# Cross-attention and 4-bit FFN: context and weights handed over in turned layouts too

**Trace summary.** One profiled execution on the slowest core, in us unless ns is written; L12 is line 12 of the kernel. 1 busy time (PEld: TensorE's weight loads), 2 busy tenths in 40 slices (PEclk: granted clock), 3 DMA queues, 4 the chain that ended last, 5 costly groups with the idle time before them and its releaser, 6 DMA issues.

```text
span 1579.6 us, 24199 instructions
## 1 busy us (share of the span) xinstructions
PE 1515.5 (96%) x7388; PEld 1156.8 (73%) x7388; DVE 1300.3 (82%) x2157; ACT 1043.7 (66%) x1686; POOL 827.2 (52%) x689
## 2 busy tenths in 40 slices
PE   5688999999999999999999999999999999999987
PEld 4455777777777777778777777777777787777765
DVE  6878888888888888888888898888889888888963
ACT  4357776666777666677766667766667776666742
POOL 3445555555455555545555554555555555555540
PEclk9999999999999999999999999999999999999988
DMA  3110111111101111110111111111111111111000
GB/s 115 34 40 27 39 43 51 42 53 53 40 27 53 41 52 53 42 48 30 53 40 53 53 40 41 39 53 40 53 53 40 40 40 53 40 53 53 14 33 35
DMA packets 23958, 71.13 MB, mean 45 GB/s; under 512 B 3712, under 2 KB 7296, under 8 KB 23936
## 3 DMA queue, kind: packets, MB, share of 16 engines
q1 hardware_dynamic: 22208, 69.28, 12.6%
q10 hardware_dynamic: 1728, 1.57, 0.3%
HBM read 54.07 MB, written 16.78 MB: 45 GB/s over the span
## 4 chain that ended last, share of the span: by engine, by line
PE 89%; DVE 5%; ACT 2%; issue 2%; POOL 1%; DMA 0%; SPq 0%; DVEq 0%
PE ob L396 13%; PE yb L236 7%; PE yb L238 7%; PE yb L237 7%; PE tb L349 7%; PE tb L340 7%; PE ob L236 4%; PE kl L236 4%; PE kl L238 4%; PE ob L238 4%; PE kl L237 4%; PE ob L237 4%; PE ql L236 3%; PE ql L238 3%; PE ql L237 3%; PE tb L357 3%
## 5 line engine op out<-in xcount | busy, mean ns | idle before, releaser
L879 POOL TENSOR_TENSOR qs<-qs,q_rz 128x512 f32<-128x512 f32 x256 | 267.6, 1045 | 398.2 <-DVE q_rz L721 397.3
L535 ACT ACTIVATE qs<-qs 128x512 f32<-128x512 f32 x256 | 162.6, 635 | 228.2 <-DVE qs L711 227.4
L530 ACT CAST qT_hi<-tb 128x512 fp32r<-128x512 f32 x256 | 150.5, 588 | 157.6 <-PE tb L340 157.6
L396 PE MATMUL ob<-kT,cT 128*128 128x512 f32 x512 | 240.3, 593 | 0.9 <-ACT o L564 0.9
L236 PE MATMUL yb<-wT_hi,xT_hi 128*128 128x512 f32 x504 | 221.3, 439 | 1.3 <-DVE x1b L751 0.8
L238 PE MATMUL yb<-wT_hi,xT_lo 128*128 128x512 f32 x504 | 201.3, 399 | 0.0
L237 PE MATMUL yb<-wT_lo,xT_hi 128*128 128x512 f32 x504 | 199.7, 396 | 0.0
L711 DVE TENSOR_TENSOR qs<-ql,q_max 128x512 f32<-128x512 f32 x256 | 176.4, 689 | 0.0
L717 DVE TENSOR_REDUCE q_rz<-qs 128x8 f32<-128x512 f32 x256 | 172.6, 674 | 3.7 <-ACT qs L535 2.6
L726 DVE TENSOR_TENSOR qT_lo<-tb,qT_hi 128x512 fp32r<-128x512 f32 x256 | 171.6, 670 | 4.6 <-ACT qT_hi L530 4.6
L706 DVE TENSOR_REDUCE q_max<-ql 128x8 f32<-128x512 f32 x256 | 174.0, 680 | 0.0
(11 more groups left out here) (113 smaller groups left out, 3517.8 us busy)
## 6 DMA issues: line engine op xcount, KB each, us to landing
cx<-in_ctx_dram SPq DMA_DIRECT2D x32, 512.0 KB, 3.2
xa<-in_x_dram SPq DMA_DIRECT2D x32, 512.0 KB, 3.3
xr<-in_x_dram SPq DMA_DIRECT2D x32, 512.0 KB, 3.2
out_dram<-x1b SPq DMA_DIRECT2D x32, 512.0 KB, 2.6
xr<-in_L_ffn_weight_q_dram ACTq DMA_DIRECT2D x12, 128.0 KB, 2.1
bias_bc<-in_L_ffn_bias_dram SPq DMA_DIRECT2D x1, 512.0 KB, 6.0
xr<-in_L_ffn_weight_q_dram SPq DMA_DIRECT2D x4, 128.0 KB, 6.5
kT<-in_L_xattn_Wk_dram SPq DMA_DIRECT2D x1, 256.0 KB, 2.9
```

Of the source, the lines that this page charges most:

```text
L396: mm = pe.matmul(ob[:], cT[:, c, :], kT[:, c, :], start=(c == 0), stop=(c == NC - 1))
L535: nc.scalar.activation(qs[:, i % 4, :], qs[:, i % 4, :], ACT.Exp).then_inc(q_exp, 1)
L879: nc.gpsimd.tensor_tensor(v, v, q_rz[:, i % 4, :].unsqueeze(2).to_broadcast([P, HEADS, DH]), ALU.mult).then_inc(q_scaled, 1)
```

**Old kernel.**

| | before |
|---|---|
| median of three runs | 1581.8 us |
| profiled execution, span | 1579.6 us |
| PE busy | 1515.5 us (96%) |
| VectorE (DVE) busy | 1300.3 us (82%) |
| ScalarE (ACT) busy | 1043.7 us (66%) |
| GpSimd (POOL) busy | 827.2 us (52%) |
| PE busy in 0 to 100 us | 63.4 us |
| PE busy in 700 to 747 us | 47.0 of 47.0 us, granted clock 1.00 |
| DMA, mean over the span | 45 GB/s |

**Computes.**

```python
# x, ctx: (32, 128, 1024) f32; Wq, Wk, Wv: (512, 128); Wo: (128, 512); 8 heads of 64
def _L0_xattn_ref(q, k, v, Wq, Wk, Wv, Wo, bo, g):
    qh = jnp.einsum('bcn,oc->bon', q, Wq).reshape(b, HEADS, DIM_HEAD, -1)
    kh = jnp.einsum('bcn,oc->bon', k, Wk).reshape(b, HEADS, DIM_HEAD, -1)
    vh = jnp.einsum('bcn,oc->bon', v, Wv).reshape(b, HEADS, DIM_HEAD, -1)
    qh = jax.nn.softmax(qh, axis=-2) * SCALE
    kh = jax.nn.softmax(kh, axis=-1)
    context = jnp.einsum('bhdn,bhen->bhde', kh, vh)
    out = jnp.einsum('bhde,bhdn->bhen', context, qh).reshape(b, HIDDEN, -1)
    out = jnp.einsum('bcn,oc->bon', out, Wo) + bo[None, :, None]
    norm = jnp.maximum(jnp.sqrt(jnp.sum(out * out, axis=1, keepdims=True)), 1e-12)
    return out / norm * g * np.sqrt(DIM)

def _dequantize_4bit(weight_q4, weight_scale):     # groups of 64 weights share a scale
    low = weight_q4 & 15
    high = weight_q4 >> 4 & 15
    q8 = jnp.stack([low, high], axis=-1).reshape(weight_q4.shape[0], -1)
    return q8 / 15.0 * (2.0 * weight_scale) - weight_scale

x = x + _L0_xattn_ref(_layernorm(x), ctx, ctx, Wq, Wk, Wv, Wo, bo, g)
x = x + jnp.einsum('bsi,oi->bso', _layernorm(x), w) + bias     # w: (1024, 1024) dequantized
```

**Patch.** The host hands over transposed copies of the context, of three attention weights, of the packed FFN weight and of its scales, beside the original context. The turned context `cT` is loaded by DMA once a batch, after the product that reads the old one. The packed weight is loaded with its input dimension on partitions, and the scales are spread over 32 partitions each by DMA. A unit is now a mask, `(w - 7.5) * scale` in one operation on VectorE, a copy on ScalarE and a subtraction on GpSimd. As low and high nibbles land on separate units, the second layernorm writes its columns in the order even, odd within each 256.

```diff
-    [("qT", 3), ("cT", 0), ("kT", 2), ("kT", 3)],
-    [("qT", 4), ("cT", 1), ("kT", 4), ("kT", 5)],
+    [("qT", 3), ("kT", 2), ("kT", 3)],
+    [("qT", 4), ("kT", 4), ("kT", 5)],
...
+        def load_pair(eng, v):
+            k, o = v // 2, slice(v % 2 * HALF, (v % 2 + 1) * HALF)
+            eng.dma_start(q4_i[v % 2], q4_t[k * P:(k + 1) * P, o]).then_inc(q4_loaded[v % 2], 16)
+            for gg in range(4):
+                eng.dma_start(w_s[v % 2][32 * gg:32 * (gg + 1), :],
+                              scale_t[4 * k + gg:4 * k + gg + 1, o].to_broadcast([32, HALF])).then_inc(q4_loaded[v % 2], 16)
...
 # sync engine, before the loop
-            for k, w in ((1, wk), (3, wo), (0, wq), (2, wv)):
+            sp.dma_start(cx[:], c_d[0:P, :]).then_inc(ctx_loaded, 16)
+            for k, w in ((1, wk_t), (0, wq_t), (2, wv), (3, wo_t)):
...
-            sp.dma_start(cx[:], c_d[0:P, :]).then_inc(ctx_loaded, 16)
-            sp.dma_start(w_s, scale_d).then_inc(small_loaded, 16)
+            sp.dma_start(xa[:], x_d[0:P, :]).then_inc(x_loaded, 16)
+            for v in range(2):
+                load_pair(sp, v)
+            sp.dma_start(cT[:], ct_d[0:N, :].rearrange("(c p) k -> p c k", p=P)).then_inc(ct_loaded, 16)
             sp.dma_start(bo_c[:], bo.rearrange("(c o) -> c o", o=1)).then_inc(small_loaded, 16)
             sp.dma_start(g_c[:], g.rearrange("a c o -> (a c) o")).then_inc(small_loaded, 16)
             sp.dma_start(bias_bc[:], f_bias.rearrange("(a n) -> a n", a=1).to_broadcast([P, OUT])).then_inc(small_loaded, 16)
-            sp.dma_start(xa[:], x_d[0:P, :]).then_inc(x_loaded, 16)
-            for u in range(4):
-                load_unit(sp, u)
 # sync engine, iteration t
+                    until(sp, m_ready, m_done)
+                    sp.dma_start(cT[:], ct_d[bass.ds(value((t + 1) * N), N), :].rearrange("(c p) k -> p c k", p=P)
+                                 ).then_inc(ct_loaded, 16)
 # TensorE
-            for which, bank in ((1, ql[1]), (3, ob), (0, ql[0])):
-                pe.wait_ge(raw_loaded[which], 16)
-                for j in range(JC):
-                    mm = pe.transpose(bank[:, j * P:(j + 1) * P], raw[:, which, j * P:(j + 1) * P], ident[:])
-                mm.then_inc(raw_turned, 1)
...
-                    for u in units_of(t, i):
-                        pe.wait_ge(w_ready, u + 1)
-                        bank = bank_for("wT", u)
-                        for c in range(4):
-                            mm = pe.transpose(bank[:, c * P:(c + 1) * P], w_f[u % 2][:, c * P:(c + 1) * P], ident[:])
-                        mm.then_inc(turned["wT"], 1)
...
-                        if i > 4 and keys:
-                            wait(pe, ctx_loaded, 16, t, 1, 16)
-                            turn_rows("cT", cx, (i - 5,))
 # ScalarE
-                def copy_c(half):
...
+                        act.wait_ge(w_ready, u + 1)
+                        nc.scalar.copy(wT_hi[w_at(u)], w_f[u % 2]).then_inc(wT_hi_done, 1)
+                        if u % 2 == 1 and u + 4 < UNITS + 1:
+                            load_pair(act, u // 2 + 2)
 # VectorE
-            dve.wait_ge(small_loaded, 64)
+            dve.wait_ge(small_loaded, 48)
...
+                dve.wait_ge(q4_loaded[v % 2], 80 * (v // 2 + 1))
+                until(dve, wT_lo_done, u - 1)
+                if u % 2 == 0:
+                    nc.vector.tensor_scalar(w_i[0], q4_i[v % 2], 15, None, ALU.bitwise_and).then_inc(w_bits, 1)
+                else:
+                    nc.vector.tensor_scalar(w_i[1], q4_i[v % 2], 4, 15, ALU.logical_shift_right,
+                                            ALU.bitwise_and).then_inc(w_bits, 1)
...
+                nc.vector.scalar_tensor_tensor(out=w_f[u % 2], in0=w_i[u % 2], scalar=-7.5, in1=w_s[u // 2 % 2],
+                                               op0=ALU.add, op1=ALU.mult).then_inc(w_ready, 1)
...
-                        nc.vector.tensor_scalar(nrm[:], xr[:], mv2[:, 0:1], rs2[:], ALU.subtract, ALU.mult
-                                                ).then_inc(xn1_done, 1)
+                        nc.vector.tensor_scalar(nrm[:].rearrange("p (k e r) -> p k e r", k=4, e=2),
+                                                xr[:].rearrange("p (k r e) -> p k e r", k=4, e=2),
+                                                mv2[:, 0:1], rs2[:], ALU.subtract, ALU.mult).then_inc(xn1_done, 1)
 # GpSimd
-            pool.wait_ge(small_loaded, 64)
+            pool.wait_ge(small_loaded, 48)
+            def step(v):
+                pool.wait_ge(q4_loaded[v % 2], 80 * (v // 2 + 1))
+                nc.gpsimd.tensor_scalar(w_s[v % 2], w_s[v % 2], W_STEP, None, ALU.mult).then_inc(w_step, 1)
+            def lo_w(u):
+                pool.wait_ge(wT_hi_done, u + 1)
+                nc.gpsimd.tensor_tensor(wT_lo[w_at(u)], w_f[u % 2], wT_hi[w_at(u)], ALU.subtract).then_inc(wT_lo_done, 1)
```

More of the change, by code:

```diff
@@ L42 @@
 NORM_MIN = 1e-12
+W_STEP = 2.0 / 15.0
 SLOTS = NC
@@ L52 @@
     [("qT", 2), ("kT", 0), ("kT", 1)],
-    [("qT", 3), ("cT", 0), ("kT", 2), ("kT", 3)],
-    [("qT", 4), ("cT", 1), ("kT", 4), ("kT", 5)],
+    [("qT", 3), ("kT", 2), ("kT", 3)],
+    [("qT", 4), ("kT", 4), ("kT", 5)],
     [("qT", 5), ("kT", 6), ("kT", 7)],
 ]
-PER = {"qT": 8, "ss": 2, "kT": 8, "cT": 2, "xT": 2, "wT": 1}
+PER = {"qT": 8, "ss": 2, "kT": 8, "xT": 2}
 UNITS = 2 * OUT // P
@@ L71, in t_delay @@
 def t_delay(what, n):
-    return {"qT": 0 if n < 6 else -1, "ss": -1, "kT": 1, "cT": 1, "xT": -2, "wT": 0}[what]
+    return {"qT": 0 if n < 6 else -1, "ss": -1, "kT": 1, "xT": -2}[what]
 def t_jobs(t):
@@ L78, in t_jobs, with build @@
     for i, slot in enumerate(T_ORDER):
-        here = [("wT", u) for u in units_of(t, i)] + list(slot)
-        jobs += [(w, n) for w, n in here
-                 if t is None or w == "wT" or 0 <= t + t_delay(w, n) < B]
+        jobs += [(w, n) for w, n in slot if t is None or 0 <= t + t_delay(w, n) < B]
     return jobs
-def build(nc, x, ctx_in, wq, wk, wv, wo, bo, g, w_q4, w_scale, f_bias, out):
+def build(nc, x, ctx_in, ctx_t, wq_t, wk_t, wv, wo_t, bo, g, q4_t, scale_t, f_bias, out):
     x_d = x.rearrange("b c n -> (b c) n")
@@ L88, in build @@
     out_d = out.rearrange("b c n -> (b c) n")
-    q4_d = w_q4.rearrange("(a p g) j -> a p (g j)", p=P, g=NG)
-    scale_d = w_scale.rearrange("(a p g) o -> p a (g o)", p=P, g=NG)
+    ct_d = ctx_t.rearrange("b n c -> (b n) c")
     with ExitStack() as stack:
@@ L145, in build @@
         raw = kT
[L146 to L150, removed]
+        q4_i = [xr[:, HALF * k:HALF * (k + 1)].bitcast(I32) for k in range(2)]
+        w_s = [x1b[:, HALF * k:HALF * (k + 1)] for k in range(2)]
+        w_i = [nrm[:, HALF * k:HALF * (k + 1)].bitcast(I32) for k in range(2)]
+        w_f = [nrm[:, HALF * k:HALF * (k + 1)] for k in range(2)]
         ones_f = sq[:, 0:P]
@@ L162, in build @@
         raw_loaded, small_loaded = [sem(f"raw_loaded{k}") for k in range(4)], sem("small_loaded")
[L163 to L167, removed]
+        q4_loaded, ct_loaded = [sem(f"q4_loaded{k}") for k in range(2)], sem("ct_loaded")
+        ones_set, ident_set, raw_copied = sem("ones_set"), sem("ident_set"), sem("raw_copied")
+        p_ready, p_copied, smalls_set, s_gneg = sem("p_ready"), sem("p_copied"), sem("smalls_set"), sem("s_gneg")
+        whi_set, w_bits, w_ready, wT_hi_done, wT_lo_done, w_step = sem("whi_set"), sem("w_bits"), sem("w_ready"), sem("wT_hi_done"), sem("wT_lo_done"), sem("w_step")
         q_logits, k_logits, m_ready, a_ready = sem("q_logits"), sem("k_logits"), sem("m_ready"), sem("a_ready")
@@ L229, in pipeline, with w_at @@
                 iteration(t)
-        def load_unit(eng, u):
-            at = slice(256 * (u % 2), 256 * (u % 2) + 256)
-            eng.dma_start(q4_i[u % 4], q4_d[u // 2, :, at]).then_inc(q4_loaded[u % 4], 16)
+        def w_at(u):
+            k, half, odd = u // 4, u // 2 % 2, u % 2
+            return (slice(None), 2 * k + odd, slice(half * HALF, (half + 1) * HALF))
+        def load_pair(eng, v):
[4 more added lines that the diff above has]
+                              scale_t[4 * k + gg:4 * k + gg + 1, o].to_broadcast([32, HALF])).then_inc(q4_loaded[v % 2], 16)
         def three_passes(pe, dst, w_hi, w_lo, m_hi, m_lo, start, stop):
@@ L244, in _ @@
         def _(sp):
-            for k, w in ((1, wk), (3, wo), (0, wq), (2, wv)):
-                if k == 3:
+            sp.dma_start(cx[:], c_d[0:P, :]).then_inc(ctx_loaded, 16)
+            for k, w in ((1, wk_t), (0, wq_t), (2, wv), (3, wo_t)):
+                if k < 2:
                     sp.dma_start(raw[:, k, :], w).then_inc(raw_loaded[k], 16)
@@ L265, in iteration @@
                 row = {d: value((t + d) * P) for d in (1, -1, 2, -2) if live(t, d)}
-                x_free, x1_used, c_turned, done = (value(v) for v in (2 * t + 2, t - 1, 2 * t + 4, 2 * t - 2))
+                x_free, x1_used, c_split, m_done, done = (value(v) for v in (2 * t + 2, t - 1, t + 2, t + 1, 2 * t - 2))
```

(85 more changed lines are left out.)

**Effect.** New time over old: 1.002, so close to no change.

The changed kernel takes 1584.89 us (median of 20 runs, 1581.58 to 1586.43), against 1581.26 us of the kernel before in the same runs: a ratio of 1.002, with a 95% interval of 1.0013 to 1.0026. It is 3.6 us slower, where 1570 was forecast.

A forecast was written before the change was run, and what follows sets the result against it. TensorE was taken to bound the steady part, its order tied to a chain through the other engines. From 1581.8 us: minus 1 (steady part), minus 16 (opening's weight units), plus 5 (late bias), about 1570 us, range 1552 to 1581.

The forecast's parts named there:

- the late bias: Opening: small constants wait for the bias, now queued behind about 2 MB more of loads; estimated 5 us of delay.
- The steady part gains almost nothing: Steady part: context transposes are filler inside the key transposes' wait for the exponential; removing them gains about 1 us in all.
- The weight units save 16 us: Opening: shorter weight units save 1.3 us in each of 8 slots and 1.5 us in each of 4, about 16 us.
- where 6 us were to be saved: Iteration -1, opening: the shorter weight unit was estimated to save 1.5 us for each of 4 slots.
- about 10 were forecast: Iteration 0, opening: the shorter weight unit was estimated to save 1.3 us for each of 8 slots.
- The strided read in the second layernorm: Second layernorm on VectorE: the strided read costs under 1 us a batch, where VectorE has slack.
- The strongest case on the other side: Opening: late bias delays 10 us, weight units through GpSimd's slow subtraction save only 4: 1588 us; slower given 0.07.

**Why the prediction was wrong.**

- **The main cause.** The change turned a forecast gain of 12 us into a loss of 3.6 by two costs in its opening. The bias and two other small loads were put behind two weight pairs and the turned context, so the first constants came at 16.9 us, not 12.25: with these loads alone issued earlier, the kernel took 1578.0 us, 6.4 us less relative to the kernel before. And GpSimd now multiplies the spread scales by 2/15, eight times: with that multiplication alone left out (weights then 7.5 times too large) the kernel took 1575.6 us, 8.8 us less. With both edits it took 1570.5 us, 14.0 us less: the costs add. That this is the forecast's 1570 is chance, since the forecast had the late bias in it and this run has neither the late bias nor the multiplication.
- **The steady part gains almost nothing: right, in the mechanism too.** The context transposes filled TensorE's wait for the exponential. Without them, TensorE waited 17.3 us for it in 27 iterations where no such wait was recorded before, and 28 iterations took 1295.5 us against 1295.8. The context part alone, on the kernel before, gave a ratio of 1.0008 (0.9999 to 1.0016).
- **The late bias costs 5 us: right.** The constants came 4.7 us late. With the small loads first they came 6.1 us earlier, at 10.8 us, and the time fell by 6.4, so the delay goes through to the end at about its full size.
- **The weight units save 16 us: the step that failed.** The prediction listed what remains of a unit as "a mask, one fused VectorE operation, a ScalarE copy and a GpSimd subtraction". It left the multiplication of the scales out of the list, though the diff has it. Before the change VectorE multiplied the packed scales once; spread over 32 partitions they are multiplied for every two units, in 1.56 us on GpSimd on average, and VectorE waited 7.6 us for it before 110 us. With the small loads first the change was 2.7 us faster than the kernel before, with constants that came 1.4 us earlier than there; so the units gave little over 1 us in place of 16, an estimate from these two figures. With the multiplication left out too the gain was 10.4 us, 9 without those 1.4, again an estimate. So the multiplication is about half of what was missing from the 16. The rest is read from the traces below and was not shown by a run of its own.
- **Where in the opening it was lost.** The start of the key maximum, against the kernel before, was 6.4 us late at its first time (4.7 from the constants; with the multiplication left out 1.6 less), 8.0 late at the end of iteration -1, where 6 us were to be saved, and 4.7 late at the end of iteration 0, which gave 3.3 us where about 10 were forecast.
- **VectorE was priced as if it ran alone (not shown by a run).** Its fused operation on 128x512 took 0.69 us while GpSimd was idle, from 49.2 to 53.67 us, and 1.69 us when it met GpSimd's subtraction, which ended at 60.10 us (start us, us, engine, line, operation, in the changed kernel):

```profile
51.91 0.69 DVE L672 SCALAR_TENSOR_TENSOR nrm<-nrm,x1b 128x512 f32<-128x512 int32 x1
...
53.67 1.28 POOL L846 TENSOR_TENSOR wT_lo<-nrm,wT_hi 128x512 fp32r<-128x512 f32 x1 [4.47 <-ACT wT_hi L568]
...
58.83 1.27 POOL L846 TENSOR_TENSOR wT_lo<-nrm,wT_hi 128x512 fp32r<-128x512 f32 x1
...
58.96 1.69 DVE L672 SCALAR_TENSOR_TENSOR nrm<-nrm,x1b 128x512 f32<-128x512 int32 x1 [2.46 <-POOL x1b L841]
```

  Over the 16 units it took 17.5 us, where 16 x 0.69 would be 11.0, and still 16.6 us with the multiplication left out. The Trainium skill, "SBUF — State Buffer", section "Who interferes with whom", says that a VectorE instruction with two SBUF inputs contends with a GpSimd instruction that reads SBUF, and that the port pair which they share is an exclusive lock. The trace agrees: the fused operation ended at 60.65, 0.55 us after the subtraction. The change moved the subtraction of the low parts from VectorE (11.0 us before) to GpSimd, and about 6 us of that came back as longer fused operations. No run took this alone away.
- **Iteration -1 gained nothing from shorter units (read from the traces).** Its four key maxima, first to last, span 21.1 us after and 19.5 before. Two chains hold it. The first is the key chain. In the changed kernel (start us, us, what; ACTq is ScalarE's queue issuing DMAs):

```profile
27.13 0.44 ACTq L238
...
27.60 0.44 ACTq L238
...
28.09 1.21 ACT ek L534 x2
...
29.35 1.97 PE tb L352 x8
...
33.51 1.24 DVE k_nmax L705
```

  ScalarE issues five DMAs for a weight pair, where it issued one for each unit before. They hold the exponential back here: the maximum ended at 26.9 us, the exponential began at 28.09. And the eight key transposes took 1.97, 1.75, 1.57 and 1.97 us in iteration -1, after TensorE had stood idle for 2.6 to 5.5 us; before the change they took 1.09 to 1.13 us, after 0.9 to 1.8 us of idle time. What the slow transposes and the slow logits behind them cost can be read from the run with the multiplication alone left out, where the key chain alone sets the pace of these slots:

```profile
33.76 1.97 PE tb L352 x8
35.73 0.43 PE kl L242
...
38.33 1.24 DVE k_nmax L704
...
40.84 1.10 PE tb L352 x8
41.94 0.24 PE kl L242
...
43.38 1.18 DVE k_nmax L704
```

  From one maximum to the next are 7.08 us with the slow TensorE (31.25 to 38.33) and 5.05 with the fast one, 2.0 us less; the four maxima span 19.3 us in this run, and 21.1 again in the run with both costs removed, where all the transposes between them are slow (1.83 to 1.97 us). The second chain is GpSimd's. In the last of these slots of the changed kernel the subtraction that splits the query input, the multiplication and the subtraction of the weight's low part follow each other from 39.00 to 42.99 us, and VectorE's work on the units behind them ends at 46.85, just as the last maximum starts (46.79). This fits what a faster TensorE alone gave: with idle-time transposes put back into the first three iterations two of the key transposes took 1.09 us, and the kernel took 1585.4 us, no less. A faster TensorE with the multiplication gone was not tried.
- **What the clock is worth over a whole execution stays open.** Among the 20 executions of the changed kernel the four with a mean granted clock of 0.986 or more took 1581.6 to 1582.9 us, the others 1583.2 to 1586.4. But with the idle-time transposes three of the four at 0.987 or more took 1587.3 to 1588.0 us, longer than most of the others.
- **The strided read in the second layernorm was forecast to cost VectorE under 1 us where it has slack.** It cost nothing: 0.812 us in the median, 0.814 before.
- **The strongest case on the other side**, a bias that delays by 10 us and units that save 4, 1588 us, came close to the 1584.9 partly by luck: the bias cost 5, not 10, the units gave about 1, not 4, and it blamed GpSimd's subtraction, where the multiplication was the larger cost. The units' saving had been priced without an item for the multiplication.

**What to carry to other kernels.**

When work leaves the path, list every operation of the new path from the diff, with its engine and its time, also those that only prepare an operand: the one that was left out of the list here cost 8.8 us, of which about 2.3 came from its place in GpSimd's order. Loads that gate the first instruction go ahead of large loads that are needed later, since a late start was carried through 1580 us in full. And a TensorE that shows no idle time at all can still be paced by a chain through other engines: look whether the work to be removed lies inside a wait before its time is counted as gain. Here a wait of 0.64 us an iteration took its place.

**What the runs showed of the hardware that was not expected.**

GpSimd's multiplication of 128x512 by a constant, one input, took 1.48 us with VectorE idle beside it (57.37 to 58.85 us), longer than its multiplication of the same size with two inputs, 1.05 us on average. A DMA issue on ScalarE's queue took 0.39 to 0.44 us of that queue, so that five in a row held it from 25.76 to 28.04 us. And TensorE ran at about half its pace while the granted clock read 1.00: in the run without the multiplication the granted clock was 1.00 from 20 to 40 us, and there the eight key transposes took 1.97 us, against 1.10 us at 40.84.
